# A vision transformer block on eight cores: 24 groups of filler matmuls and a refitted order of work

### Which function is being tuned?

```python
def reference(x, ...):                        # x: 64 x 3 x 224 x 224
    h = _L0_tok_ref(x, ...)                   # 196 patches + class token, 192 wide
    h = h + _L0_attn_ref(_layernorm(h), ...)  # 8 heads of 96, position bias
    h = h + _L0_ffn_ref(_layernorm(h), ...)   # 12 gated heads of 64
    return h
...
    # _L0_attn_ref
    logits = jnp.einsum('bhqd,bhkd->bhqk', q, k) * scale
    logits = logits + _pos_bias(rel_emb, s)[None]
    attn = jax.nn.softmax(logits, axis=-1)
    ctx = jnp.einsum('bhqk,bhkd->bhqd', attn, v)
    return jnp.einsum('bhsd,hde->bse', ctx, w_o)
...
    # _L0_ffn_ref
    q = _layernorm(q, q_norm_w, q_norm_b)
    k = _layernorm(k, k_norm_w, k_norm_b)
    attn = jax.nn.softmax(jnp.einsum('bhqd,bhkd->bhqk', q * scale, k), axis=-1)
    o = jnp.einsum('bhqk,bhkd->bhqd', attn, v)
...
    o = (masked_gates[..., None] * o).reshape(B, N, H * HD)
    return o @ proj_w + proj_b
```

### What does the change do?

A new step `keep_warm` stands 24 times in TensorE's order: 6 times among the first image's attention heads, 6 times at places 144 to 154 (the last image's attention, beside the gated heads of the image before it), and 12 times at places 213 to 255 (the last image's gated heads). Each takes the next `bank_q`, waits until it is free, writes two products of the identity into it and gives it back at once. Nothing reads them. All other tables of places are new as well, for all engines and images; a few lines of them stand for the rest.

```diff
-A_AT = [-3.041, -0.771, 0.273, 1.83, 2.687, 4.799, 4.831, 6.098]
+A_AT = [-4.294, -1.693, -0.598, 1.354, 1.712, 3.825, 4.399, 6.053]
...
     LAST: {
-        "f": [67.715, 67.716, 74.215, 74.216, 79.51, 79.511, 87.398, 87.399, 98.225, 98.226, 103.829, 103.83],
+        "f": [69.598, 69.599, 75.828, 75.829, 82.186, 82.187, 88.406, 88.407, 98.928, 98.929, 105.457, 105.458],
     },
...
 PE_ONCE = {
-    "project_first": [292.286],
-    "warm_up2": [-138.279],
-    "turn_rel": [-128.398],
-    "warm_up3": [-64.901],
+    "project_first": [285.025],
+    "warm_up2": [-132.68],
+    "turn_rel": [-129.796],
+    "warm_up3": [-43.523],
+    "keep_warm": [-0.674, 1.936, 2.213, 5.255, 11.151, 11.194, 143.997, 147.493, 147.508, 149.404, 150.76, 154.013,
+                  213.353, 217.822, 218.708, 223.521, 227.722, 230.826, 232.741, 234.294, 247.599, 249.508, 252.646, 254.925],
 }
...
 SP_ONCE = {
-    "write_distances": [-139.854],
-    "load_w2": [-81.647, -57.624],
-    "read_distances": [-76.501],
-    "load_bqk": [23.52],
-    "load_wo": [25.446],
-    "load_biases": [14.375],
-    "load_wp": [25.823],
+    "write_distances": [-120.295],
+    "load_w2": [-68.306, -30.173],
+    "read_distances": [-68.278],
+    "load_bqk": [10.595],
+    "load_wo": [-5.45],
+    "load_biases": [13.792],
+    "load_wp": [20.903],
 }
...
+KEEP_WARM = 2
 WARM_UP = (10, 6, 16, 10)
...
-BANK_ORDER = [(img,) + fill_name(what, i) for what, img, i in PE_ORDER if what in FILLS_AT]
+BANK_ORDER = [(img,) + fill_name(what, i) for what, img, i in PE_ORDER if what in FILLS_AT or what == "keep_warm"]
 BANK_USE = {use: n for n, use in enumerate(BANK_ORDER)}
...
+            def keep_warm(i):
+
+                use = (0, "keep_warm", i)
+                q_wait_free(pe, use)
+                for n in range(KEEP_WARM):
+                    ins = nc.tensor.matmul(q_bank(use)[:, 0:128], ident[:, :], ident[:, :], start=True, stop=True)
+                    if n == 0:
+                        q_filled(ins, use)
+                ins.then_inc(s_q_free[BANK_USE[use] % BANKS_Q], 1)
+
             for what, a, i in PE_ORDER:
                 if what in FILLS_AT:
                     fill(a, fill_name(what, i))
+                elif what == "keep_warm":
+                    keep_warm(i)
                 elif what == "score":
                     score(a)
```

More of the change, by code:

```diff
@@ L129 @@
 FILLS_AT = {
[L130 to L139, removed]
+    "tok": [-187.697, -168.604],
+    "x1t": [-108.801],
+    "v1": [-38.673, -36.554, -35.627, -21.389],
+    "qk1": [-19.553, -15.589, -12.412, -11.982, -2.566, 1.009],
+    "out": [12.314, 13.204],
+    "x2t": [16.504],
+    "qk2": [18.462, 18.517, 18.554, 19.444, 19.639, 21.225],
+    "v2": [20.744, 22.595, 28.913, 30.842],
+    "ft": [26.628, 26.948, 30.415, 31.72, 32.645, 37.254],
+    "proj": [44.952, 45.481],
 }
@@ L142 @@
     1: {
[L143 to L152, removed]
-    },
-    2: {
[L155 to L164, removed]
-    },
@@ L190 @@
-    5: {
[L191 to L200, removed]
-    },
-    6: {
[L203 to L212, removed]
+        "tok": [-14.349, -12.32],
@@ new lines @@
+        "x1t": [-8.43],
+        "v1": [-5.906, -5.447, -5.178, -3.749],
+        "qk1": [-2.874, -1.188, 0.168, 2.437, 4.01, 4.905],
+        "out": [13.484, 14.593],
+        "x2t": [19.091],
+        "qk2": [20.31, 20.599, 21.04, 22.087, 22.153, 22.419],
+        "v2": [23.88, 24.196, 30.052, 31.257],
+        "ft": [26.857, 27.406, 29.099, 31.496, 34.811, 36.691],
+        "proj": [45.292, 48.662],
+    },
+    2: {
+        "tok": [-14.914, -11.12],
+        "x1t": [-7.985],
+        "v1": [-5.459, -4.525, -1.306, -0.205],
+        "qk1": [-1.621, 0.985, 1.97, 2.736, 3.576, 4.102],
+        "out": [13.989, 15.085],
+        "x2t": [18.238],
+        "qk2": [18.602, 18.801, 19.229, 20.389, 22.006, 23.447],
+        "v2": [22.175, 24.725, 28.919, 32.961],
+        "ft": [27.578, 27.636, 30.07, 31.856, 34.166, 35.915],
+        "proj": [44.918, 46.535],
+    },
@@ new lines @@
+    3: {
+        "tok": [-12.89, -11.517],
+        "x1t": [-6.934],
+        "v1": [-4.492, -3.723, -1.959, -1.432],
+        "qk1": [-1.338, -0.465, 0.945, 2.65, 3.882, 7.33],
+        "out": [14.025, 15.769],
+        "x2t": [18.284],
+        "qk2": [19.153, 19.305, 19.682, 21.316, 22.134, 22.733],
+        "v2": [22.531, 23.592, 27.688, 30.331],
+        "ft": [26.846, 26.878, 29.192, 31.421, 34.457, 35.245],
+        "proj": [43.918, 46.215],
+    },
+    4: {
+        "tok": [-12.621, -12.096],
+        "x1t": [-6.812],
+        "v1": [-5.2, -3.677, -3.17, -2.968],
+        "qk1": [-1.305, 0.078, 0.814, 1.783, 3.464, 4.772],
+        "out": [13.177, 14.388],
+        "x2t": [16.728],
+        "qk2": [17.543, 18.014, 20.512, 21.14, 21.749, 22.536],
+        "v2": [22.837, 23.793, 28.409, 31.86],
+        "ft": [27.204, 27.352, 30.309, 32.886, 35.119, 36.44],
+        "proj": [45.47, 50.115],
+    },
@@ new lines @@
+    5: {
+        "tok": [-13.755, -10.217],
+        "x1t": [-6.619],
+        "v1": [-4.275, -3.401, -2.882, -2.439],
+        "qk1": [-1.849, -0.074, 0.584, 3.342, 5.069, 5.152],
+        "out": [13.86, 14.634],
+        "x2t": [18.474],
+        "qk2": [19.26, 20.241, 20.445, 20.599, 22.011, 23.027],
+        "v2": [23.63, 25.237, 31.325, 32.457],
+        "ft": [27.242, 29.021, 31.589, 32.481, 34.492, 36.166],
+        "proj": [46.03, 51.261],
+    },
+    6: {
+        "tok": [-10.917, -10.799],
+        "x1t": [-7.151],
+        "v1": [-3.458, -3.176, -2.783, -2.509],
+        "qk1": [-3.404, -0.837, 0.997, 1.335, 2.499, 4.904],
+        "out": [13.309, 13.309],
+        "x2t": [16.923],
+        "qk2": [17.662, 17.75, 18.323, 18.928, 19.984, 20.267],
+        "v2": [22.295, 27.535, 29.093, 32.329],
+        "ft": [28.375, 30.982, 31.575, 34.027, 37.337, 38.768],
+        "proj": [71.692, 77.929],
@@ L213 @@
     },
     LAST: {
[L215 to L224, removed]
+        "tok": [-12.98, -11.878],
@@ L225 @@
+        "x1t": [-5.702],
+        "v1": [-3.95, -3.123, -3.114, -2.168],
+        "qk1": [-2.383, -0.308, -0.046, 1.091, 3.171, 5.248],
+        "out": [15.896, 16.002],
+        "x2t": [21.071],
+        "qk2": [22.413, 22.446, 24.93, 24.963, 25.901, 39.838],
+        "v2": [28.816, 43.894, 54.139, 66.556],
+        "ft": [58.42, 58.697, 69.843, 81.161, 84.828, 88.527],
+        "proj": [175.103, 176.74],
     },
@@ L229 @@
 HEADS_ON_PE = {
-    "a": {"turn_p": 3.684, "mix": 4.602, "score": -0.022},
-    "f": {"turn_p": 2.665, "mix": 4.502, "score": 0.409},
+    "a": {"turn_p": 3.876, "mix": 5.325, "score": -0.968},
+    "f": {"turn_p": 4.266, "mix": 4.201, "score": 0.037},
 }
@@ L253 @@
+        "mix": [3.776, 4.817, 4.136, 4.802, 5.302, 5.325, 4.969, 5.165],
+        "score": [-0.415, 0.343, -0.37, -0.733, 0.817, 0.435, 1.049, 0.396],
     },
     ('a', 4): {
-        "turn_p": [3.153, 3.488, 4.276, 3.399, 3.592, 3.126, 3.222, 4.303],
-        "mix": [4.748, 5.052, 4.611, 5.669, 5.432, 5.411, 5.531, 5.12],
-        "score": [0.377, 0.35, 0.752, 0.371, 0.059, 1.251, -0.014, 0.891],
+        "turn_p": [3.176, 3.14, 4.178, 3.347, 4.215, 3.835, 3.876, 4.751],
+        "mix": [4.26, 5.079, 4.647, 5.902, 5.654, 5.901, 5.722, 5.325],
@@ L313 @@
+        "mix": [14.703, 4.201, 10.499, 4.201, 11.231, 4.201, 18.431, 4.201, 17.218, 4.201, 16.8, 4.201],
+        "score": [-4.933, 0.037, -3.47, 0.037, 0.879, 0.037, -2.327, 0.037, -6.237, 0.037, 1.285, 0.037],
     },
@@ L339 @@
+        "exps": [0.616, 1.781, 0.92, 0.97, 1.264, 1.221, 1.0, 0.413],
+        "ctx_copy": [4.672, 4.599, 4.237, 4.99, 4.501, 4.73, 4.136, 3.794],
     },
     ('a', 4): {
-        "pt_copy": [2.392, 3.682, 3.041, 2.411, 3.712, 3.224, 2.383, 2.53],
-        "exps": [0.557, 0.05, -0.194, -0.036, 0.905, 0.871, 1.102, 1.013],
-        "ctx_copy": [5.303, 4.527, 3.761, 4.732, 4.794, 4.518, 4.703, 4.172],
+        "pt_copy": [2.55, 3.809, 3.331, 2.6, 3.904, 3.645, 2.575, 2.998],
+        "exps": [0.946, 0.123, -0.126, 0.068, 0.839, 0.944, 1.175, 0.875],
@@ L399 @@
+        "exps": [-2.243, 0.126, -1.053, -0.986, -1.76, -0.162, -1.988, 0.126, -3.019, -1.826, -2.217, -0.613],
+        "ctx_copy": [15.138, 5.75, 21.415, 5.75, 18.584, 5.75, 24.055, 5.75, 20.778, 5.75, 25.173, 5.75],
     },
@@ L401 @@
 HEADS_ON_DVE = {
-    "a": {"recip": 1.901, "maxes": -3.577},
-    "f": {"maxes": 1.129, "recip": 2.541},
+    "a": {"recip": 1.219, "maxes": -1.527},
+    "f": {"maxes": 1.102, "recip": 1.154},
 }
@@ L471 @@
 HEADS_ON_POOL = {
-    "a": {"scale": -3.222},
-    "f": {"scale": 3.044},
+    "a": {"scale": -4.987},
+    "f": {"scale": 4.652},
 }
@@ L527 @@
 ACT_AT = {
-    "v_copy": [-61.983, -35.629],
-    "split_hi1": [-87.287],
-    "qk_copy": [-34.444, -30.569, -21.156, -11.06, -7.661, 0.901],
-    "x_thirds": [-136.897],
-    "split_hi2": [11.916],
-    "squares": [12.499, 15.071, 17.588, 20.725],
-    "gate_exps": [26.179],
-    "turned": [26.234, 26.928, 28.966, 31.7, 33.89, 35.74],
```

(353 more changed lines are left out.)

505 lines of the change are left out of this document (163 added, 342 removed).

### What does the profiler show before the change?

One profiled execution on the slowest core, in us unless ns is written; L12 is line 12 of the kernel. 1 busy time (PEld: TensorE's weight loads), 2 busy tenths in 40 slices (PEclk: granted clock), 3 DMA queues, 4 the chain that ended last, 5 costly groups with the idle time before them and its releaser, 6 DMA issues.

```text
span 593.7 us, 12277 instructions; the slowest of 8 cores (592.1 to 593.7 us)
## 1 busy us (share of the span) xinstructions
PE 556.3 (94%) x3894; PEld 479.0 (81%) x3894; DVE 380.7 (64%) x1289; ACT 415.1 (70%) x1248; POOL 261.3 (44%) x240
## 2 busy tenths in 40 slices
PE   5876889999999999999999999999999999999686
PEld 5865778888899877987899778988898888977565
DVE  1735667866586657655785657676676668658741
ACT  3336846897678667797858867788768778885382
POOL 3006433733382427532562326433472348446341
PEclk9886899999999999999999999999999999999798
DMA  8799430040004000040003100030000000000000
GB/s 157 143 127 188 120 81 2 1 81 2 1 2 84 10 1 2 2 92 1 1 2 75 18 2 1 11 81 2 2 2 12 2 1 1 11 2 2 10 2 12
DMA packets 26721, 19.95 MB, mean 34 GB/s; under 512 B 10694, under 2 KB 26075, under 8 KB 26465
## 3 DMA queue, kind: packets, MB, share of 16 engines
q1 hardware_dynamic: 26657, 19.17, 16.3%
HBM read 17.75 MB, written 1.41 MB: 32 GB/s over the span
## 4 chain that ended last, share of the span: by engine, by line
PE 78%; ACT 6%; SPq 5%; DVE 4%; issue 3%; POOL 3%; DMA 1%; POOLq 0%; ACTq 0%; DVEq 0%
PE bank_q L1388 18%; PE bank_t L1527 9%; PE bank_q L1459 7%; PE bank_c L1542 7%; PE bank_s L1516 6%; PE bank_s L1505 6%; PE bank_c L1553 6%; PE bank_q L1366 5%; PE bank_q L1477 5%; PE bank_q L1395 5%; PE bank_q L1468 3%; ACT prob L1655 2%; ACT ximg L1692 1%; DMA late<-in_L_ffn_wg_w 1%; SPq L1244 1%
## 5 line engine op out<-in xcount | busy, mean ns | idle before, releaser
L2108 POOL TENSOR_TENSOR prob<-prob,rec 99x394 f32<-99x394 f32 x160 | 146.8, 922 | 214.6 <-DVE rec L2003 135.3
L1664 ACT ACTIVATE probt<-bank_t 99x396 f32<-99x396 f32 x160 | 77.5, 500 | 31.5 <-PE bank_t L1527 26.9
L1655 ACT ACTIVATE prob<-bank_s,negmax 99x197 f32<-99x197 f32 x192 | 79.5, 426 | 19.2 <-DVE negmax L1989 16.8
L2102 POOL TENSOR_TENSOR ss<-ss,eps_pow 99x12 f32<-99x12 f32 x32 | 73.8, 2313 | 43.2 <-DVE ss L1900 43.0
L1527 PEld LDWEIGHTS bank_t<-ident,prob 99*99 99x99 f32 x640 | 73.1, 168 | 15.5 <-issue 6.8
L1527 PE MATMUL bank_t<-ident,prob 99*99 99x99 f32 x640 | 81.9, 257 | 3.8 <-POOL prob L2108 3.8
L1989 DVE TENSOR_REDUCE negmax<-bank_s 99x2 f32<-99x394 f32 x96 | 51.7, 564 | 31.9 <-PE bank_s L1516 29.1
L1655 ACT ACTIVATE prob<-prob,negmax 99x197 f32<-99x197 f32 x128 | 57.4, 451 | 11.4 <-DVE negmax L1985 10.0
L1979 DVE CUSTOM_DVE_ANT_0 prob<-bank_s,dist 99x197 f32<-99x197 f32 x128 | 41.4, 360 | 22.6 <-PE bank_s L1505 10.8
L1642 ACT ACTIVATE late<-bank_q,aff 128x198 f32<-128x198 f32 x96 | 44.5, 521 | 14.8 <-PE bank_q L1468 14.2
L1542 PE MATMUL bank_c<-probt,values 99*96 99x198 f32 (+1 forms) x256 | 53.9, 335 | 0.7 <-ACT probt L1664 0.6
(11 more groups left out here) (143 smaller groups left out, 1265.3 us busy)
## 6 DMA issues: line engine op xcount, KB each, us to landing
ximg<-in_x SPq DMA_DIRECT2D x24, 196.0 KB, 4.1
ximg<-in_x SPq DMA_DIRECT2D x24, 189.0 KB, 4.9
qk<-in_L_ffn_qkv_w SPq DMA_DIRECT2D x1, 1152.0 KB, 12.1
dist<-dist_ext SPq DMA_DIRECT2D x7, 148.0 KB, 7.2
bqk<-in_L_ffn_qkv_b SPq DMA_DIRECT2D x1, 594.0 KB
out<-h1b SPq DMA_DIRECT2D x8, 74.2 KB
out<-h1b SPq DMA_DIRECT2D x8, 73.5 KB
dist<-in_L_tok_W SPq DMA_DIRECT2D x2, 288.0 KB, 3.9
```

Source lines behind the costliest of these rows:

```text
L1655: ins = nc.scalar.activation(prob[n % 4][:, r, 0:SEQ], a, ACT.Exp, bias=negmax[n % 4][:, r:r + 1], accum_out=psumr[n % 4][:, r:r + 1])
L1664: nc.scalar.activation(probt[n % PROBTS][:, :, :].rearrange("p a n -> p (a n)"), bank_t[n % BANKS_T][0:ROWS, 0:2 * COLS], ACT.Copy).then_i ...
L2102: nc.gpsimd.tensor_tensor(b, a, eps_pow[0:ROWS, 0:n], ALU.pow).then_inc(done, 1)
L2108: nc.gpsimd.tensor_tensor(pr, pr, rec[n % 4][:, :].unsqueeze(2).to_broadcast([ROWS, TILES, SEQ]), ALU.mult).then_inc(s_prob, 1)
```

### How fast was the old version?

| | us |
|---|---|
| median of 3 runs | 598.19 (595.53 to 650.17) |
| profiled execution, its own time | 595.55 |
| its span, slowest core | 593.7 (all cores 592.1 to 593.7) |
| TensorE busy | 556.3 (94%) |
| VectorE busy | 380.7 (64%) |
| ScalarE busy | 415.1 (70%) |
| GpSimd busy | 261.3 (44%) |

### Did it help?

The kernel now needs 0.68% more time.

| | before | changed |
|---|---|---|
| median, us | 596.50 (12 runs) | 600.57 (12 runs) |
| ratio | 1 | 1.0068, 95% interval 1.0051 to 1.0085 |
| profiled execution, its own time | 595.55 | 604.89 |
| spans of its cores | 592.1 to 593.7 | 599.1 to 603.1 |
| TensorE busy on the slowest core | 556.3 | 567.2 |

The change makes the kernel 0.68% slower. Each ratio in this document comes from fast executions of both kernels alone and so need not be the quotient of the two medians beside it.

A forecast was written before the change was run, and what follows sets the result against it. The prediction took a single in-order TensorE stream, full for most of the span, as the bound. Fillers at +2 us and reordering at 1 us of gain, against a profiled 595.6 us and a median of 598.2, gave 597 us, between 591 and 603.

The forecast's parts named there:

- fillers alone: All 24 filler groups: +5.3 us of charged TensorE time less 3.4 us won by the clock, about +2 us.
- the reordering: Every engine and image: a few microseconds either way at the start and tail, counted as 1 us of gain.
- The step that the reordering can move little where TensorE is full: Most of the span, TensorE working 15.00 of 15.00 us at clock 1.00: a new order can move little there.
- The price of a filler: On TensorE, a group of two matmuls was to cost about 0.5 to 0.6 us, from warm-up matmuls of 313 ns each.
- 1.7 won: Tail, 582 to 585 us and the 3 us behind it: fillers were to win about 1.7 us by the clock.
- the 2 us charged: The eighteen groups in or near gaps of first image and tail: a fifth of their 10 us, 2 us.
- The 1.7 us to be won by the clock in the start: At 66 to 72 us, clock 0.82 and 0.61: fillers were to win about 1.7 us.
- the larger clock dip: Clock 0.50 at 558 us, behind GpSimd's 3.72 us power: fillers can't win it, as no group stands ahead in that gap.
- The rival with the banks: All 24 groups stall TensorE waiting for projection banks: 13 us on top, about 611 us; slower by over 2% had chance 0.06.

### Why was the prediction wrong?

**What decided the outcome.** The new order of the other work made the kernel slower by 1.16% (ratio 1.0116, 1.0084 to 1.0148, with the fillers taken out), and the fillers gave, by the point values, less than half of it back, so that 1.0068 is left. Two parts of the order's loss were timed: the new order only from the second image to the start of the last took 1.0068, only in the first image's start 1.0037. The prediction's sum had the opposite signs: fillers alone +2 us and the reordering -1 us. Measured were 7.8 us of loss for the order alone (604.69 us against 596.89) and about 4.1 us of gain for the fillers in it (600.57 against 604.69).

**The step that the reordering can move little where TensorE is full failed.** This step decided the error. The prediction took a TensorE busy for 15.00 of 15.00 us as an engine that other orders can't slow, and counted 1 us of gain for the reordering. In the middle, between the second image's first transpose and the last image's, TensorE is busy for 98.9% of the time (381.78 of 386.10 us) at clock 1.00, and the new order makes the same matmuls last 389.95 to 390.29 us on core 2 in every kernel that has it, with or without fillers, with the old start or the new one; 386.10 to 386.18 us in every one that has the old. The other cores say the same: 389.9 to 390.4 us against 386.1 to 386.3, but for three cores of old-order kernels at 387.6 to 387.7. A busy engine was not an engine at its peak: 2.8 of those 3.9 us appeared as busy time. In the last image's attention, full as well, the new order without fillers costs another 2.7 us (84.6 to 87.3, median of the cores).

**The price of a filler was near.** A group costs 0.62 to 0.64 us on TensorE, and 0.5 to 0.6 was said. That fillers alone cost about 2 us came out in the old order: there the same 24 groups took 0.37% or 2.2 us. The six in the last attention cost 2.9 us there on core 2 (2.7 in the median of the cores), where 3.3 was said. The twelve in the tail shortened it by 0.3 us net in the median, where the sum had about 0.4 (1.7 won, two thirds of the 2 us charged). The 1.7 us to be won by the clock in the start are not seen: with fillers in the old order the start took 85.7 us against 85.0, a difference smaller than that between cores.

**But the fillers were priced in the old order, and they run in the new one.** There the first twelve groups cost less than the times resolve (with them 1.0068, without them 1.0070); in the traces the six in the last attention cost about 1.0 us (88.2 against 87.3, median of the cores) of their 3.7 us of work. The new order has some room at their places, and has it by being longer than the old one's 84.6 us. And the twelve in the tail give back 2.8 us instead of 0.3.

**That the larger clock dip can't be won held in the old order.** The tail is what follows the first score of the last image's gated heads, when no other image is left to overlap. The prediction left out the stretch at clock 0.50 behind GpSimd's 3.72 us power, as no group stands ahead of it in that gap. With the fillers in the old order this stretch is still there on all eight cores, 7 to 10 us long, and the first filler of the tail starts 5.3 to 5.7 us into the tail, when most of it is over. What went, on all eight cores, is the second low stretch, at 579 to 588 us on core 2. In the new order the tail is another: without fillers its low stretches begin 5 us or more after its start and add up to 8 to 22 us on a core, and the twelve groups, which begin 4.2 to 4.9 us after its start, leave none of these but for the last 3 us or less of the kernel. The one of 3 us that the changed kernel has there ends before the first of them starts (core 2: 570 and 572.3 us), so they did not shorten that one, and with the last twelve groups alone it is absent. Why is open. The tail takes 33.1 us with all groups and 32.6 with the last twelve, instead of 35.9 (medians of the cores). TensorE's clock as the Trainium skill tells it ("TensorE: Matmul & The Clock Gate", What's actually happening) is throttled by default and released by activity; by that, the trace agrees: the tail's clock on core 2 went from 0.81 to 0.95 and 1.00 with 7.6 us of filler work more. The clock alone isn't time, though: in the old order the fillers raised it from 0.76 to 0.89 and the stretch shrank from 37.7 to 36.9 us only.

**The rival with the banks did not happen.** Had each group stalled the stream by its turn of the projection bank, the changed kernel would have taken about 611 us. On the profiled slowest core TensorE idled 0.3 us for a bank before the filler line and 1.7 us of issue, all 24 groups together.

**The start.** The new order's start costs 0.37%, by the medians of that comparison 0.23%. One suspect was cleared by a run: a weight pass of GpSimd placed behind the first head's scaling, which held a small VectorE operation up for 2.64 us. With that move alone the kernel took 596.02 us against 596.54. What in the start costs the time is open, and so is which swaps make the middle longer; TensorE's waits there are many and at most 0.8 us long.

**The number.** The forecast of 597 us lay 1.2 us below the median of 598.19 us then known, while the prediction's own sum, +2 - 1 = +1 us, leads to 597 only from the profiled 595.6 us. The time is 600.57 us against 596.50, slower beyond its interval. That it lies inside the stated 591 to 603 us is owed to the width of the range: the two terms behind it were off by 9 and by 6 us in opposite directions.

### What carries over to other kernels?

When a change adds something small and refits an order as well, time the two apart before explaining either: here the fillers were the visible part and the order the costly one. An engine at 99% busy can still lose 1% to another order of the same work; compare the length of a stretch between two events of the program, not busy shares, and do it on all cores, as one core can be the odd one. Price fillers in the order in which they will run: the same twelve groups gave 0.3 us in one order and 2.8 in another. A filler can't shorten a low-clock stretch that is over before it starts, so look at both times, and read what fillers return from the length of the stretch, not from the clock.

### What did the runs show of the hardware?

VectorE's negation of 99x2 elements normally takes 0.17 us (the median of 64 in the kernel before). Started beside GpSimd's 2.63 us subtraction of 64x1159 elements it took 2.64 us and ended with it, in the new order and again when only that pass was moved. The Trainium skill ("SBUF — State Buffer", SBUF: two separate sides) has the port pair that the two engines share as an exclusive lock, taken for the whole instruction by whichever starts first, GpSimd's operation or a VectorE operation in a two-port mode or with two SBUF inputs, while the other waits; by that, the trace agrees, with 2.64 us beside 2.63 (GpSimd started 0.01 us earlier). No run shows in which mode the negation ran.
